# A decoder block on one core: a group's row transfers held until TensorE has no value products, and the value products moved apart

## Chip, core and metric

The kernel runs on one core of one Trainium2 chip. The metric is the device time in microseconds of one execution, from several executions of the same program. Beside it stands one profiled execution with a trace of every engine.

## What is computed

128 sequences of 64 tokens with 128 features go through one decoder block: linear attention with rotary embedding, cross attention to a context, and a layer of eight experts of which each token uses two, beside a shared one.

```python
x = x + attn(layernorm(x), Wq, Wk, Wv, Wo)     # 16 heads of 8; phi = elu + 1, causal sums of k and k v
x = x + cross(layernorm(x), ctx, ctx, mask)    # 16 heads of 8; softmax over 64 keys
x = x + ffn(layernorm(x))                      # below
...
probs = softmax(xn @ gate_w.T)
tk_probs, tk_idx = top_k(probs, 2)
out = swiglu(xf, sWg, sWu, sWd)
for e in range(8):
    out = out + w[:, e:e+1] * swiglu(xf, Wg[e], Wu[e], Wd[e])
```

## The kernel before

The 8192 tokens are 64 tiles of 128 rows, in 16 groups of four tiles. A first phase (to about 545 us of the trace) takes the groups through three stages, a (linear attention), b (cross attention) and c (layer norm, gate, routing), as a software pipeline: `step(s)` works on group `a = s`, `h = s - 1`, `b = s - 2`, `c = s - 3`, `d = s - 4`, and on `f = s + 1`, `e = s + 2` for what is prepared ahead. Every engine has a `step` of its own, written out by hand in the order in which that engine runs it; the loop over s is unrolled, and engines meet only at semaphores. A second phase (to about 645 us) runs the shared expert, and a third one the eight experts over rows gathered by expert.

What TensorE does for one group, with the names that stand in the rows:

- `scores(a, b, j)` (L543, L561, L568), j from 0 to 3: scores of both attentions for two sequences each, into `pair_x` and `pair_y`. ScalarE copies the first ones through a ReLU into `Am` (`a_mask`, L958), VectorE subtracts the maxima of the others into `Ex` (`b_shift`, L1443 and L1447), ScalarE takes the exponential (`b_exp`, L987).
- `a_values(a, j)` (L605) and `b_values(b, j)` (L676): the value products. Each is 64 matmuls of 18 columns with 64 weight loads of 32 columns, from `Am`, and from `ExT`, the transposed `Ex`. `b_probs_T(b, j)` (L659) makes that transpose into `pair_x`, and ScalarE copies it out (`b_probs_evac`, L993), signalling `b_eTd`. The last matmul signals `a_av` or `b_av`.
- `a_k_T` and `a_q_T` (L505, L506): 16 transposes in all of the rotated keys and queries; `a_k_T` waits for `c_read`, which VectorE gives in `c_index` (L1538, `c_base`). `c_norm_T` (L688) transposes the rows that ScalarE normalised in `c_norm` (L905, `c_row`), `a_project` is L485, `c_positions` L708 to L716, `c_logits` L698.

What GpSimd (POOL in the rows) does in a step: four small operations for each reciprocal root (`rsqrt`, L1179 to L1184), `c_variance` (L1189 to L1195), the blocked copies `Qblk` and `Kblk` that scores read (`a_block`, `b_block`, L1200), the rotation's second half `phi` (`a_rope`, L1224), and `c_scatter`: the indirect transfers that write a group's rows, twice each, to the list of the expert chosen (`routed`, L1251). A group has four tiles with two choices, so eight transfers. The first waits for the routing of the group (`tick`, L1170); they signal `c_sc`, which is waited for two groups later and before the experts begin. GpSimd's operations wait in the order in which they are written, so whatever waits holds all that is behind it.

SyncE loads the next group's context (1 MB) once in a step.

## Time and profile before

| | us |
|---|---|
| median of 3 executions | 881.07 |
| lowest and highest | 876.57 and 886.79 |
| the profiled execution's own time | 876.54 |
| span of its trace, first to last instruction | 874.7 |

The profiled execution is 0.5% under the median. 1.8 us lie outside the span. TensorE's mean granted clock is 0.967 of full speed, TensorE is busy for 86% of the span, VectorE for 74%, ScalarE for 67% and GpSimd for 64%. Idle time that the trace can put down to nothing that it shows is called "issue" in the rows.

### The profile page before, as it was taken

To read this page: it belongs to the slowest core of one execution; us is meant where nothing else is said; L and a number is where in the kernel's file an instruction comes from. 1 tells how busy PE (TensorE), PEld (TensorE's weight loads), DVE (VectorE), ACT (ScalarE), POOL (GpSimd) and SP (SyncE) were. 2 spreads that over 40 slices of the span, in tenths; PEclk is the share of its full clock that TensorE was granted. 3 is DMA by queue.
4 is the path that set the end of the run, shared out by engine and by line. 5 is a ranking of instruction groups with operands and counts; after the bars stand their busy time and mean duration, and the time that the engine had idled before them with its cause. 6 is when DMAs were issued, how large, how long until landed. Compare 5 with 4: busy or idle time off the path is not lost.

```text
span 874.7 us, 37321 instructions
## 1 busy us (share of the span) xinstructions
PE 753.4 (86%) x14611; PEld 593.8 (68%) x14611; DVE 649.2 (74%) x1704; ACT 588.5 (67%) x1185; POOL 559.2 (64%) x761
## 2 busy tenths in 40 slices
PE   3688989889988988998898887996899999999880
PEld 2465666666666766666675555885789999998770
DVE  2245788898889988997888897687577777778763
ACT  2466788788879978987887666441366666666540
POOL 5355355878877886798677776358046666665641
PEclk9698999999999999999999998998999999999996
DMA  9301111022122202211220204102123333337756
GB/s 244 90 16 38 52 52 51 28 70 61 40 60 62 67 28 70 60 47 55 61 67 29 76 22 133 56 16 72 47 58 87 87 93 90 89 107 202 217 155 180
DMA packets 96039, 68.55 MB, mean 78 GB/s; under 512 B 9680, under 2 KB 88027, under 8 KB 95872
## 3 DMA queue, kind: packets, MB, share of 16 engines
q1 hardware_dynamic: 84592, 47.95, 20.7%
q0 software_dynamic: 8640, 16.93, 5.8%
q8 instruction: 121, 1.98, 1.0%
q10 hardware_dynamic: 2640, 1.31, 0.5%
q14 instruction: 46, 0.38, 0.2%
HBM read 43.05 MB, written 24.02 MB: 77 GB/s over the span
## 4 chain that ended last, share of the span: by engine, by line
PE 42%; issue 17%; DVE 14%; POOL 10%; ACT 8%; SPq 6%; DMA 2%; POOLq 0%; ACTq 0%; DVEq 0%
POOL mixed L1346 8%; PE pair_x L568 6%; PE pair_x L659 5%; PE bank L676 4%; PE bank L485 4%; ACT Am L958 3%; PE bank L605 3%; PE pair_x L735 2%; PE bank L747 2%; PE pair_y L735 2%; SPq L401 2%; PE bank L505 2%; PE pair_x L543 2%; SPq L404 2%; PE pair_y L561 2%
## 5 line engine op out<-in xcount | busy, mean ns | idle before, releaser
L1346 POOL DMA_INDIRECT mixed<-f_y,f_x x142 | 138.1, 973 | 108.2 <-issue 62.3
L1251 POOL DMA_INDIRECT routed<-c_row,c_idx x128 | 132.5, 1035 | 41.5 <-issue 41.4
L1136 ACT ACTIVATE qk<-pair_x 128x256 f32<-128x256 f32 x142 | 54.7, 385 | 62.4 <-PE pair_x L855 62.4
L873 PEld LDWEIGHTS bank<-Qblk,Am 128*128 128x128 f32 x568 | 84.7, 192 | 16.2 <-issue 5.8
L958 ACT ACTIVATE Am<-pair_x 128x1024 f32<-128x1024 f32 x64 | 65.3, 1020 | 42.1 <-PE pair_x L568 41.8
L1200 POOL TENSOR_TENSOR Kblk<-ctxT,con 128x512 f32<-128x512 f32 x64 | 66.4, 1049 | 40.1 <-PE pair_y L568 30.5
L568 PE MATMUL pair_x<-Qblk,KQ 32*64 32x256 f32 x1024 | 88.0, 407 | 4.6 <-issue 4.6
L873 PE MATMUL bank<-Qblk,Am 128*128 x568 | 88.0, 278 | 1.4 <-DVE Am L1759 0.8
L568 PE MATMUL pair_y<-Kblk,KQ 32*64 32x256 f32 x1024 | 86.5, 408 | 0.0
L1447 DVE TENSOR_TENSOR Ex<-pair_y,mx 128x1024 f32<-128x1024 f32 x64 | 78.4, 1225 | 2.2
L993 ACT COPY ExT<-pair_x 128x1024 f32<-128x1024 f32 x64 | 64.6, 1009 | 22.4 <-PE pair_x L659 21.9
L1754 DVE TENSOR_TENSOR rot<-qk,pair_x 128x256 f32<-128x256 f32 x142 | 59.7, 421 | 26.8 <-ACT qk L1136 26.5
L1443 DVE TENSOR_REDUCE mx<-pair_y 128x16 f32<-128x1024 f32 x64 | 77.2, 1206 | 2.8 <-PE pair_y L568 2.8
L659 PE MATMUL pair_x<-con,Ex 128*128 128x128 f32 x512 | 70.0, 281 | 7.5 <-ACT Am L958 6.7
L987 ACT ACTIVATE Ex<-Ex 128x1024 f32<-128x1024 f32 x64 | 67.3, 1051 | 6.2 <-DVE Ex L1447 6.2
L1200 POOL TENSOR_TENSOR Qblk<-qT,con 128x512 f32<-128x512 f32 x48 | 51.1, 1066 | 27.6 <-DVE qT L1395 27.5
L855 PE MATMUL pair_x<-wup_hi,f_xT_hi 128*128 x142 | 68.1, 480 | 0.3 <-DVE f_xT_lo L1749 0.2
L659 PEld LDWEIGHTS pair_x<-con,Ex 128*128 128x128 f32 x512 | 56.7, 143 | 14.1 <-issue 11.9
L605 PEld LDWEIGHTS bank<-Vblk,Am 128*32 128x32 f32 x4096 | 44.3, 111 | 29.4 <-issue 26.1
L605 PE MATMUL bank<-Vblk,Am 128*32 128x18 f32 x4096 | 52.2, 188 | 12.2 <-issue 9.8
L1141 ACT ACTIVATE f_y<-bank,f_x 128x128 f32<-128x128 f32 x142 | 52.3, 368 | 14.1 <-PE bank L873 6.4
L676 PE MATMUL bank<-Cblk,ExT 128*32 128x18 f32 x4096 | 47.0, 187 | 12.7 <-issue 6.7
(203 smaller groups left out, 2040.2 us busy)
## 6 DMA issues: line engine op xcount, KB each, us to landing
f_x<-routed SPq DMA_DIRECT2D x142, 65.0 KB, 1.9
ctxD<-in_ctx SPq DMA_DIRECT2D x32, 256.0 KB, 4.2
ctxP<-in_ctx SPq DMA_DIRECT2D x16, 256.0 KB, 2.9
maskB<-in_mask_BxS_if SPq DMA_DIRECT2D x16, 256.0 KB, 4.3
Cblk<-mixed SPq DMA_DIRECT2D x16, 256.0 KB, 3.2
Kblk<-mixed SPq DMA_DIRECT2D x16, 256.0 KB, 3.6
block_out<-X SPq DMA_DIRECT2D x11, 256.0 KB
mixed<-f_y,f_x POOLq DMA_INDIRECT x142, 2.4
```

The costliest lines, as they stand in the source:

```text
L568: return pe.matmul(banks[first_bank + q // C][half * T:(half + 1) * T, s * RH * T:(s + 1) * RH * T], stationary[rows, par, (2 * j + s) * T ...
L605: ins = pe.matmul(num[s * T + q:s * T + q + TQ, r // RH, :, r % RH, :], Am[:, j % 2, r // RH, s, r % RH, q:q + TQ], Vblk[:, par, 2 * j + s ...
L659: ins = pe.transpose(banks[s][:, rp * P:(rp + 1) * P], Ex[:, j % 2, rp // 2, s, rp % 2 * 2:rp % 2 * 2 + 2, :] .rearrange("p r n -> p (r n) ...
L676: ins = pe.matmul(banks[B_O][s * T + q:s * T + q + TQ, at:at + 2 * E9], ExT[:, j % 2, s, 2 * i + r, 1 - c, q:q + TQ], Cblk[:, par, 2 * j + ...
L855: ins = pe.matmul(banks[F_UP[n % 2]][:, :], x_part[:, u % 3, :], w_part[:, bass.ds(e, 1), :, :].rearrange("p o m i -> p (o m i)"), start=( ...
L873: ins = pe.matmul(banks[F_O[n % 2]][:, 0:D], f_hT[:, u % 3, c * P:(c + 1) * P], wdn[:, bass.ds(e, 1), c, :].rearrange("p o d -> p (o d)"), ...
L958: act.activation(Am[:, j % 2].rearrange("p i s r n -> p (i s r n)"), pair_x[:, :], ACT.Relu)\
L1200: return pool.tensor_tensor(dst[:, j, :, :, :], both.to_broadcast([P, 2, RH, T]), rows, ALU.mult)
L1251: pool.indirect_dma_start(routed[:, :], bass.IndirectOffsetOnAxis(ap=c_idx[:, par, t, n:n + 1], axis=0), c_row[:, par, t, n, :], None, bou ...
L1346: pool.indirect_dma_start(mixed[:, :], bass.IndirectOffsetOnAxis(ap=f_x[:, u, D + 1:D + 2].bitcast(I32), axis=0), f_y[:, u, :], None, boun ...
L1443: dve.tensor_reduce(mx[:, j % 2, :], scores, AX, ALU.max).then_inc(S["b_mx"], 1)
L1447: dve.tensor_tensor(Ex[:, j % 2].rearrange("p i s r n -> p (i s r) n"), scores, mx[:, j % 2, :].rearrange("p (r o) -> p r o", o=1).to_broa ...
```

## The change

On TensorE, `b_values(b - 1, 2)` moves from the head of the step (ahead of the first scores) to behind `b_probs_T(b - 1, 3)`. `b_values(b, 0)` moves from directly ahead of `b_values(b, 1)` to ahead of `b_probs_T(b, 1)`. `c_norm_T` moves ahead of `a_k_T`. ScalarE's copy of `c_norm_T`'s result moves ahead of `a_norm(e)`.

On GpSimd, the eight transfers of a group are issued one by one, numbered k from 0 to 7. While TensorE still works on stage a or b, the first waits for the second-last `a_values` of the step, 1 to 3 for the last, 4 for `b_values(b - 1, 2)` and 5 to 7 for `b_values(b - 1, 3)` of the next step. The blocks, `a_rope` and `rsqrt(c)` are in another order around them, and more of them stand behind the transfers.

```diff
@@ block.tensor, step
-                if on(b - 1):
-                    b_values(b - 1, 2, odd)
                 scores(a, b, 0, par)
...
                     b_probs_T(b - 1, 3, a, 0)
+                    b_values(b - 1, 2, odd)
...
+                if on(c):
+                    c_norm_T(c, h, odd)
                 if on(f):
                     a_k_T(f, h, d)
                 shared(s, 4)
-                if on(c):
-                    c_norm_T(c, h, odd)
                 if on(b):
+                    b_values(b, 0, par)
                     b_probs_T(b, 1, a, 2)
                 if on(f):
                     a_q_T(f, h, c)
-                if on(b):
-                    b_values(b, 0, par)
@@ block.scalar, step
                     a_mask(a, 2)
+                if on(c):
+                    c_norm_evac(c, odd)
                 if on(e):
                     a_norm(e)
...
-                if on(c):
-                    c_norm_evac(c, odd)
@@ block.gpsimd
+            def values_of_a(a, j):
+                if a in range(GROUPS):
+                    pool.wait_ge(S["a_av"], NP * a + j + 1)
+            def values_of_b(b, j):
+                if b in range(GROUPS):
+                    pool.wait_ge(S["b_av"], NP * b + j + 1)
...
-                if on(d - 1) and (not s_is_last(s - 1)):
-                    c_scatter(d - 1, odd, 2)
+                sent = on(d - 1) and not s_is_last(s - 1)
+                if sent:
+                    values_of_a(a - 1, NP - 1)
+                    for k in range(1, 4):
+                        c_scatter(d - 1, odd, k)
+                if on(a):
+                    a_block(a, 2, par)
+                if sent:
+                    values_of_b(b - 1, 2)
+                    c_scatter(d - 1, odd, 4)
                 if on(e) and (not s_before(s, -1)):
                     rsqrt(e, a_mv, a_rs, a_nm, S['a_ag'], S['a_pw'], S['a_rsd'], S['a_xnd'])
...
-                if on(d - 1) and (not s_is_last(s - 1)):
-                    c_scatter(d - 1, odd, 3)
+                if sent:
+                    values_of_b(b - 1, 3)
+                    for k in range(5, GT * TOP):
+                        c_scatter(d - 1, odd, k)
+                if on(f):
+                    a_rope(f)
+                if on(c):
+                    rsqrt(c, c_mv, c_rs, c_nm, S['c_ag'], S['c_pw'], S['c_rsd'], S['c_xf'])
                 if on(b):
                     b_block(b, 3, par)
...
-                if on(h):
-                    b_block(h, 0, odd)
-                if on(f):
-                    a_rope(f)
-                if on(h):
-                    b_block(h, 1, odd)
-                if on(c):
-                    rsqrt(c, c_mv, c_rs, c_nm, S['c_ag'], S['c_pw'], S['c_rsd'], S['c_xf'])
                 if on(a):
                     a_block(a, 3, par)
                 if on(h):
+                    b_block(h, 0, odd)
+                    b_block(h, 1, odd)
                     b_block(h, 2, odd)
...
-                if not s_is_last(s) and on(d):
-                    c_scatter(d, par, 0)
...
+                if not s_is_last(s) and on(d):
+                    values_of_a(a, 2)
+                    c_scatter(d, par, 0)
                 if on(f):
                     a_block(f, 1, odd)
-                if not s_is_last(s) and on(d):
-                    c_scatter(d, par, 1)
```

TensorE in the middle of a step in the steady part, before: the positions' last matmuls, then the transposes of keys, of the normalised rows, of the probabilities, of the queries, and two value products in a row.

```order
L716 MATMUL bank<-c_sel,ones 128x8 x4
L505 MATMUL bank<-con,rot 128x128 [waits c_read,a_r2,a_r1]
...
L688 MATMUL bank<-con,c_row 128x128 [waits a_x1,c_xf]
L659 MATMUL pair_x<-con,Ex 128x128 [waits a_am,b_e]
L505 MATMUL bank<-con,rot 128x128 [waits c_xfTd,a_r2,a_r1]
...
L676 MATMUL bank<-Cblk,ExT 32x18 [waits b_yd,b_cb,b_eTd]
L676 MATMUL bank<-Cblk,ExT 32x18 x31
L676 MATMUL bank<-Cblk,ExT 32x18 [waits b_eTd]
```

The same place of the changed kernel.

```order
L716 MATMUL bank<-c_sel,ones 128x8 x4
L688 MATMUL bank<-con,c_row 128x128 [waits a_x1,c_xf]
...
L505 MATMUL bank<-con,rot 128x128 [waits c_read,a_r2,a_r1]
...
L676 MATMUL bank<-Cblk,ExT 32x18 [waits b_yd,b_cb,b_eTd]
L676 MATMUL bank<-Cblk,ExT 32x18 x31
L659 MATMUL pair_x<-con,Ex 128x128 [waits a_am,b_e]
...
L505 MATMUL bank<-con,rot 128x128 [waits c_xfTd,a_r2,a_r1]
...
L676 MATMUL bank<-Cblk,ExT 32x18 [waits b_eTd]
```

The first of the two value products now stands ahead of the transposed probabilities of the next pair, 16 transposes away from the second; the normalised rows stand ahead of the keys. (The order counts once a matmul of float32 that is no transpose, where the trace has two rows for it: the 64 matmuls of a value product are 32 here.)

GpSimd from the end of one step into the next, before: all the transfers of a group with the other work between them.

```order
L1170 TENSOR_TENSOR tick<-minus_half 128x1 [waits c_ch,c_tick,c_put,c_idxd]
L1251 DMA routed<-c_row,c_idx 69376x130 x2
L1200 TENSOR_TENSOR Qblk<-qT,con 128x512 [waits a_s,a_ph]
L1251 DMA routed<-c_row,c_idx 69376x130 x4
L1179 TENSOR_TENSOR a_rs<-a_mv,epsilon 128x4 [waits a_xnd,a_ag]
L1180 TENSOR_TENSOR a_nm<-a_mv,minus_one 128x4
L1182 TENSOR_TENSOR a_rs<-a_rs,minus_half 128x4 [waits a_pw]
L1184 TENSOR_TENSOR a_nm<-a_nm,a_rs 128x4 [waits a_pw]
L1200 TENSOR_TENSOR Qblk<-qT,con 128x512 [waits a_s]
L1251 DMA routed<-c_row,c_idx 69376x130 x2
```

The same place of the changed kernel, where lines are numbered two lower (L1249 is the transfer, L1168 the `tick`, L1222 `phi`).

```order
L1168 TENSOR_TENSOR tick<-minus_half 128x1 [waits c_ch,c_put,c_tick,c_idxd,a_av]
L1249 DMA routed<-c_row,c_idx 69376x130
L1198 TENSOR_TENSOR Qblk<-qT,con 128x512 [waits a_s,a_ph]
L1249 DMA routed<-c_row,c_idx 69376x130 [waits a_av]
L1249 DMA routed<-c_row,c_idx 69376x130 x2
L1198 TENSOR_TENSOR Qblk<-qT,con 128x512 [waits a_s]
L1249 DMA routed<-c_row,c_idx 69376x130 [waits b_av]
...
L1182 TENSOR_TENSOR a_nm<-a_nm,a_rs 128x4 [waits a_pw]
L1249 DMA routed<-c_row,c_idx 69376x130 [waits b_av]
L1249 DMA routed<-c_row,c_idx 69376x130 x2
L1222 TENSOR_TENSOR phi<-qk,con 128x128x4 [waits a_kT_ps,a_qkd]
```

Four waits for value products are new, and `phi` stands directly behind the last three transfers.

## Rows read from the trace of the kernel before

**Rows 1.** The page: TensorE's line of busy time, and one DMA queue.

```profile
PE 753.4 (86%) x14611; PEld 593.8 (68%) x14611; DVE 649.2 (74%) x1704; ACT 588.5 (67%) x1185; POOL 559.2 (64%) x761
...
q8 instruction: 121, 1.98, 1.0%
```

**Rows 2.** Busy time by stretch: one of eleven steps from 138.0 to 471.5, and their sum.

```profile
227.80:259.20 31.40, 27.11 (x798) 20.18 (x797) 26.77 (x73) 25.89 (x44) 24.03 (x37) 1.00 0.19 54
...
sum 333.50, PE 298.33 PEld 220.89 DVE 290.57 ACT 282.98 POOL 264.80; mean PE 27.12 PEld 20.08 DVE 26.42 ACT 25.73 POOL 24.07
```

**Rows 3.** Waits from 138.0 to 471.5: total us, times, longest.

```profile
PE bank L505 <- DVE c_base L1538: 10.2, 11, 1.4
PE bank L605 <- issue: 8.8, 12, 1.1
PE bank L676 <- issue: 6.2, 5, 1.7
PE pair_x L568 <- issue: 3.4, 4, 1.0
...
PE pair_y L561 <- issue: 1.0, 1, 1.0
```

**Rows 4.** Timeline of TensorE in the step of 227.8 to 259.2.

```profile
242.61 1.04 PE L659 MATMUL pair_x<-con,Ex 128*128 128x128 f32 x8
...
244.54 0.96 PE L676 MATMUL bank<-Cblk,ExT 128*32 128x18 f32 x90
247.22 0.51 PE L676 MATMUL bank<-Cblk,ExT 128*32 128x18 f32 x38 [1.72 <-issue]
...
251.26 0.31 PE L605 MATMUL bank<-Vblk,Am 128*32 128x18 f32 x13 [1.10 <-issue]
...
253.32 0.96 PE L605 MATMUL bank<-Vblk,Am 128*32 128x18 f32 x64
...
254.80 0.90 PE L676 MATMUL bank<-Cblk,ExT 128*32 128x18 f32 x64
```

**Rows 5.** Timeline of TensorE in the step before the first transfers.

```profile
123.43 1.30 PE L676 MATMUL bank<-Cblk,ExT 128*32 128x18 f32 x128
126.23 0.29 PE L561 MATMUL pair_y<-bias,query 64*128 64x256 bf16 x2 [1.18 <-issue]
```

**Rows 6.** Chain of the end, in order of time, 228 to 262.

```profile
228.40 1.73 PE bank L485 x8
...
230.85 0.37 DVE b_rec L1454
...
240.97 0.17 DVE c_base L1538
...
241.28 0.30 PE bank L505
```

**Rows 7.** Groups of GpSimd, 138.0 to 471.5.

```profile
L1251 POOL DMA_INDIRECT routed<-c_row,c_idx x88 | 91.5, 1039 | 26.7 <-issue 26.7
L1200 POOL TENSOR_TENSOR Kblk<-ctxT,con 128x512 f32<-128x512 f32 x43 | 44.5, 1052 | 20.4 <-PE pair_y L568 16.5 <-DVE ctxT L1436 3.8
```

**Rows 8.** Timeline of GpSimd in that step: first and last root operation of group c.

```profile
234.78 0.21 POOL L1179 TENSOR_TENSOR c_rs<-c_mv,epsilon 128x4 f32<-128x4 f32 x1
...
236.34 0.20 POOL L1184 TENSOR_TENSOR c_nm<-c_nm,c_rs 128x4 f32<-128x4 f32 x1
```

**Rows 9.** Timeline of ScalarE in the same step.

```profile
238.43 1.63 ACT L905 ACTIVATE c_row<-X,c_nm,c_rs 128x128 f32<-128x128 f32 x4
...
243.69 1.01 ACT L993 COPY ExT<-pair_x 128x1024 f32<-128x1024 f32 x1 [0.29 <-PE pair_x L659]
```

**Rows 10.** Timeline of TensorE one step earlier: its last product for group a.

```profile
221.87 0.87 PE L605 MATMUL bank<-Vblk,Am 128*32 128x18 f32 x64
```

**Rows 11.** Timeline near the end of the first phase: GpSimd's roots for stage b, and their user.

```profile
511.89 0.20 POOL L1184 TENSOR_TENSOR b_nm<-b_nm,b_rs 128x4 f32<-128x4 f32 x1
512.78 1.64 ACT L905 ACTIVATE b_xn<-X,b_nm,b_rs 128x128 f32<-128x128 f32 x4
```

More of the change, by code:

```diff
@@ L1239, in c_destination, with c_scatter @@
                 pool.tensor_scalar(c_place[:, :, :], c_place[:, :, :], float(GN), None, ALU.add).then_inc(S["c_next"], 1)
-            def c_scatter(d, par, t):
-                if t == 0:
+            def c_scatter(d, par, k):
+                if k == 0:
                     pool.wait_ge(S["c_idxd"], d + 1)
@@ L1249, in c_scatter @@
                     carry_wait(1).then_inc(S["c_tick"], 1)
-                for n in range(TOP):
-                    pool.indirect_dma_start(routed[:, :], bass.IndirectOffsetOnAxis(ap=c_idx[:, par, t, n:n + 1], axis=0),
-                                            c_row[:, par, t, n, :], None, bounds_check=ROWS - 1, oob_is_err=False)\
-                        .then_inc(c_sc[par], 16)
+                t, n = divmod(k, TOP)
+                pool.indirect_dma_start(routed[:, :], bass.IndirectOffsetOnAxis(ap=c_idx[:, par, t, n:n + 1], axis=0),
+                                        c_row[:, par, t, n, :], None, bounds_check=ROWS - 1, oob_is_err=False)\
+                    .then_inc(c_sc[par], 16)
             def split_shared_weights():
@@ L1275, in step @@
                 odd = 1 - par
-                if on(d - 1) and (not s_is_last(s - 1)):
-                    c_scatter(d - 1, odd, 2)
+                sent = on(d - 1) and not s_is_last(s - 1)
[8 more added lines that the diff above has]
+                    c_scatter(d - 1, odd, 4)
                 if on(e) and (not s_before(s, -1)):
                     rsqrt(e, a_mv, a_rs, a_nm, S['a_ag'], S['a_pw'], S['a_rsd'], S['a_xnd'])
-                if on(a):
-                    a_block(a, 2, par)
                 if s_is_last(s):
@@ L1290, in step @@
                     c_destination(d, par)
-                    for t in range(GT):
-                        c_scatter(d, par, t)
-                if on(h):
-                    b_block(h, 0, odd)
-                if on(f):
-                    a_rope(f)
-                if on(h):
-                    b_block(h, 1, odd)
-                if on(c):
-                    rsqrt(c, c_mv, c_rs, c_nm, S['c_ag'], S['c_pw'], S['c_rsd'], S['c_xf'])
+                    for k in range(GT * TOP):
+                        c_scatter(d, par, k)
                 if on(a):
```

## The prediction

> **What bounds the kernel now.** I read the page first. TensorE is busy for 86% of the span, more than any other engine, with 14611 matmuls and as many weight loads [rows 1]. Then the steps of the first phase, cut from one `a_project` to the next: eleven of them take 333.5 us, 30.3 us each, and in them TensorE is busy for 27.1 us, VectorE for 26.4, ScalarE for 25.7 and GpSimd for 24.1 [rows 2]. So a step has 3.2 us in which TensorE stands still, and no engine has much room. The second and third phase are not touched; the whole question lies in these steps, in the four ahead of them and in the few that follow until the first phase ends.
>
> What does TensorE wait for? By the waits, for `c_base` 10.2 us in 11 steps (ahead of `a_k_T`), and for nothing that the trace shows 8.8 + 6.2 + 3.4 + 1.0 = 19.4 us, 1.8 us a step [rows 3]. That second kind is the one to look at. The timeline of one step shows where it is: inside or right behind value products. The pair `b_values(b, 0)`, `b_values(b, 1)` stops after 90 of its 128 matmuls for 1.72 us, the next product after 51 of 64 for 1.10 us, and the two after that are stretched to 0.96 and 0.90 us without a gap [rows 4], where an undisturbed pair takes 1.30 us, 0.65 a product [rows 5]. (A product alone is written 0.74 us, with the end of its last matmul in it.)
>
> Why there? The queue of TensorE's instructions fetched 121 packets, 1.98 MB, 16 KB each [rows 1]. That is one packet for each 121 matmuls with their loads (14611 / 121). A pair of products, 128 matmuls in 1.30 us, eats more than a whole packet; a step, 798 matmuls in 30.3 us, eats one in 4.6 us. My reading is that the engine runs out of instructions where value products stand close. That the waits are of nothing else fits: the operands of these products are there, since they stop in the middle.
>
> Do the transfers of GpSimd take part? The row against it: in the step before the first transfer, the pair is followed by a gap of 1.18 us all the same [rows 5], and that step's other unexplained gap is shorter. So crowding alone makes most of the stall, and a transfer near it can at most lengthen a fetch. I give the greater part of the gain to the moved products, and little to the held transfers.
>
> A sentence apart: the Trainium skill (Runtime: NRT & Kernel Launch, section Instruction fetch mechanics) says that instructions come in blocks of 16 KiB, 256 instructions, which agrees with the 16 KB a packet here; it also says that a crossing is "mostly hidden" and that fetching is covered by the issue of instructions. By that part the idle time is no fetch and the change would give none of it back; that is the third rival.
>
> **The parts of the change.**
>
> *Value products apart.* From the start of the pair at 244.54 to the end of the last product of group a at 254.28 there are 9.74 us, of them 1.72 + 1.10 = 2.82 idle, so 6.9 us of work; four products stand in it [rows 4]. If supply sets the 9.7 us, the same four products now may use more time for nothing: between the first and the second of them stand the 16 transposes of `b_probs_T(b, 1)` and `a_q_T`, which took 1.93 us (242.61 to 244.54) [rows 4]. Work from the first product to the end of the last is then 6.9 + 1.9 + a wait of 0.3 (below) = 9.1 us. The supply is short by 9.7 - 9.1 = 0.6 us instead of 2.8, a fifth. Beside it, the sixth product `b_values(b - 1, 2)` no longer stands right behind these four. One step in three has its stalls while the context is loaded, and these may not follow the count, so I let a third remain: two thirds of 19.4 are 12.9 us. Bounds: all of it (19.4), and nothing.
>
> Outside the eleven steps the same pair stands in the two steps before them (1.18 us in the row shown [rows 5]) and in the one behind; two thirds of about 3 x 1.2 are 2.4 us.
>
> *`b_values(b, 1)` closer to its operand.* It needs the copy of `b_probs_T(b, 1)`, which began 1.08 us after the transposes began and took 1.01 (242.61, then 243.69 to 244.70) [rows 4, 9], 2.09 us in all. Now only `a_q_T` stands between, so the product can't start before 2.1 us after the transposes start, while TensorE is there after 1.93 less the wait that was in it: 0.2 to 0.4 us of new waiting a step, 0.3 x 14 = 4.2 us at most, counted above for the supply.
>
> *`c_norm_T` ahead of `a_k_T`.* It takes 0.4 us (half of a group of eight transposes of 1.04 less the last one's end [rows 4]) and now lies in the wait for `c_base`, 0.9 us a step [rows 3], if the normalised rows are there. That would be worth 0.4 x 11 = 4.4 us. It cancels the 4.2 us of the part above, and I put both at nothing together. `a_k_T` itself can't start earlier: from the reciprocal behind `b_values(b - 1, 3)` at 230.85 VectorE works without a gap to `c_base`, and `a_k_T` starts at 241.28 [rows 6], 10.4 us later. That stretch stays as it is.
>
> *GpSimd's queue.* A transfer costs 1.04 us and 0.30 before it (91.5 and 26.7 over 88) = 1.34, a block 1.05 [rows 7]. Counted from the end of the last `a_values` (222.74 [rows 10]): before, the roots of group c are ready at 236.54 [rows 8], 13.8 us later, and ScalarE uses them at 238.43 [rows 9], 15.7 us later. Changed: three transfers 4.0 and a block 1.05 end at 5.1; the wait for `b_values(b - 1, 2)` lasts to 5.7 (`b_values(b - 1, 3)` is read at 230.85, 8.1 us after 222.74, and it and the 1.73 us of `a_project` now stand behind [rows 6]); one transfer 1.3, the roots of group e 1.7, three transfers 4.0, `a_rope` 2.1 (two operations of a block's size), the roots of c 1.76 (234.78 to 236.54 [rows 8]): 16.6. So these roots come 0.9 us after ScalarE could take them. ScalarE then ends the rows at 16.6 + 1.6 = 18.2; `a_k_T` started at 241.28, 18.5 us after that same end. So the delay is just inside the slack, the 0.4 us of `c_norm_T` fit in 18.2 to 18.6, and I cost it at nothing; each further 0.1 us of lateness, though, would fall on all 12 steps. The blocks, which waited 16.5 us for scores in 11 steps [rows 7], have room of 1.5 us a step. Behind them the roots of stage b, at the head of the tail steps without stage a, had 512.78 - 512.09 = 0.7 us of slack [rows 11] and get some 2 us of queue ahead; I take +1.5 us there, from 0 to 3.
>
> *What is late next.* Without stalls TensorE's part from `a_k_T` to the end of `b_values(b - 1, 3)` is some 17.8 us (20.9 us less 2.8 idle and 0.3 stretched), and with VectorE's 10.4 the step is 28.2 us. VectorE's own work from `c_base` on is as long: 26.4 us busy [rows 2] less the 10.1 before make 16.3, and with small gaps 17 to 18. So no step can pass below some 28.2 us: at most 2.1 us a step, 23 us in eleven. The forecast (29.1 us) stays above it.
>
> **Sum**, against the profiled execution: 876.5 - 12.9 - 2.4 + 1.5 = 862.7 us. This execution was 0.5% under the median of 881.07; on the scale of the median that is 881.1 x 862.7 / 876.5 = 867 us, 1.6% faster. A measurement of this kernel can tell about 1% from no change.
>
> **The rivals.**
>
> *All stalls go.* 19.4 + 3.6 us less, and 0 in the tail: 853.5 of 876.5, 858 on the median's scale. For it: transfers also leave the crowded stretch. Against: that stretch still holds four products, and steps end at VectorE's pace. 12%.
>
> *The stalls only move.* The same 798 matmuls a step need the same packets; a product at the end of the step moved into the stretch with `a_project`, and the next shortage comes in scores instead. Then 4 us are won of 19.4 and 1.5 lost: 874, on the median's scale 878.5. The row for it is the gap behind the pair in scores [rows 5], not in a product. 17%.
>
> *The idle time is no fetch.* As the skill's page named above has it, fetching would be covered; then the gaps belong to something that the change leaves, and only the tail's 1.5 us and up to 1 us from `b_values(b, 1)`'s operand count: 879, on the median's scale 883. Against it stands the stop after 90 of 128 matmuls with all operands there. 7%. Here, or with the one before, would also fall that transfers are held but come down on other value products.
>
> *Slower: the roots of c come too late.* GpSimd has 8 x 1.34 + 15.4 = 26 us of work in a step of 29, and four new waits. If the waits end later or transfers bunched three in a row cost more than 1.34, all behind them is late: `c_norm`, then `Am` behind it on ScalarE, `c_norm_T` and now `a_k_T` behind it on TensorE. From 18.5 us on (my count is 18.2) each microsecond costs 12. It makes the kernel slower than before from 1.2 us of lateness; with 2 us and the gain kept it would be 862.7 + 24 = 887, on the median's scale 891. 9%.
>
> **How the numbers follow.** Forecast with half to four fifths of the stalls gone, 859 to 872 on the median's scale: 55%. Faster by over 1% is under 872.3: the forecast and all stalls gone, 0.66. Within 1%: the two middle rivals and a rim of the forecast, 0.25. Slower: 0.09. The range takes in all of the forecast, most of the first rival and half of the third: 857 to 882.
>
> **What the changed profile would show.** The same eleven steps at 29.1 us each; idle time by issue inside L605, L676, L568 and L561 of 6 to 7 us instead of 19.4; products near 0.65 to 0.75 us; the wait for `c_base` down to some 0.5 us a step; a wait of L676 for `ExT` of 0.2 to 0.4 us a step; the transfers in a four and a three, none under a value product; the roots of c ready about 0.9 us after ScalarE is free. Wrong would make it: issue idle that stays near 20 us, `c_row` waiting for `c_nm` by over a microsecond, or `Am` late for `b_probs_T`.

## The result, and the profile after

The changed kernel takes 887.19 us (median of 26 runs, 883.15 to 898.78), the kernel before 879.54 us on the same chip (26 runs). The ratio is 1.0099, interval [1.0074, 1.0124]: the change makes the kernel 1% slower, where 1.6% faster was forecast. (The ratio is taken from undisturbed executions alone, so it is not exactly the quotient of the two medians.)

First the page of the changed kernel: the line of busy times, and the queue that fetches instructions (before: [rows 1]).

```profile
PE 758.1 (86%) x14611; PEld 594.9 (67%) x14611; DVE 659.8 (75%) x1704; ACT 588.5 (67%) x1185; POOL 564.8 (64%) x761
...
q8 instruction: 121, 1.98, 1.0%
```

VectorE, whose work the change doesn't touch, is busy for 10.6 us more (649.2 before). Eleven steps of the changed kernel, from one `a_project` to the next (start:end, length, busy time of PE, PEld, DVE, ACT, POOL, granted clock, DMA share, GB/s): a step at full granted clock, a step at 0.95, the sum.

```profile
230.70:261.90 31.20, 27.36 (x810) 20.03 (x798) 28.08 (x73) 26.00 (x45) 24.63 (x36) 1.00 0.19 54
261.90:294.00 32.10, 28.61 (x804) 21.29 (x797) 28.22 (x73) 25.86 (x45) 24.93 (x36) 0.95 0.18 53
...
sum 345.20, PE 306.43 PEld 226.28 DVE 303.16 ACT 285.15 POOL 259.48; mean PE 27.86 PEld 20.57 DVE 27.56 ACT 25.92 POOL 23.59
```

The kernel before, cut at the same places, needs 335.0 us for the same eleven steps. So a step grew from 30.45 to 31.38 us on average, and these 10.2 us are more than the whole difference of the two spans, 882.6 and 874.7 us. The loss lies in the steps, not in the tail or the later phases.

TensorE's waits from 138.0 to 471.5 in the changed kernel (total us, times, longest), against [rows 3]:

```profile
PE bank L688 <- ACT c_row L903: 18.5, 10, 2.0
...
PE pair_y L561 <- DVE Ex L1460: 3.4, 4, 0.9
PE bank L605 <- issue: 2.6, 4, 0.9
...
PE pair_y L561 <- issue: 0.4, 1, 0.4
```

Most of the idle time that the change was to remove is gone: 3.0 us by issue instead of 19.4. In its place stands a wait of `c_norm_T` for the normalised rows, 18.5 us in ten steps (1.9 us in nine of them), and one of the first scores for VectorE. One step of TensorE shows both. The first row is `b_values(b - 1, 3)`; the two products that were a pair before stand at 246.04 and 248.91 and have no stop by issue any more (against [rows 4]); one of the four products of that stretch still stops, for 0.85 us:

```profile
232.67 0.74 PE L676 MATMUL bank<-Cblk,ExT 128*32 128x18 f32 x64
...
244.57 0.66 PE L688 MATMUL bank<-con,c_row 128*128 128x128 f32 x4 [1.93 <-ACT c_row L903]
...
246.04 0.74 PE L676 MATMUL bank<-Cblk,ExT 128*32 128x18 f32 x64
...
248.91 0.74 PE L676 MATMUL bank<-Cblk,ExT 128*32 128x18 f32 x64 [0.23 <-ACT ExT L991]
...
252.93 0.31 PE L605 MATMUL bank<-Vblk,Am 128*32 128x18 f32 x13 [0.85 <-issue]
...
257.29 0.29 PE L561 MATMUL pair_y<-bias,query 64*128 64x256 bf16 x2 [0.65 <-DVE Ex L1460]
...
263.82 0.74 PE L676 MATMUL bank<-Cblk,ExT 128*32 128x18 f32 x64
```

GpSimd in the same step: from transfer 4 to the roots of c [rows 8], and the blocks behind.

```profile
231.63 1.01 POOL L1249 DMA_INDIRECT routed<-c_row,c_idx  x1 [1.88 <-PE bank L676]
...
238.57 2.05 POOL L1222 TENSOR_TENSOR phi<-qk,con 128x512 f32<-128x512 f32 x2
...
242.16 0.61 POOL L1182 TENSOR_TENSOR c_nm<-c_nm,c_rs 128x4 f32<-128x4 f32 x1
242.73 1.04 POOL L1198 TENSOR_TENSOR Kblk<-ctxT,con 128x512 f32<-128x512 f32 x1
...
244.73 3.04 POOL L1198 TENSOR_TENSOR Kblk<-ctxT,con 128x512 f32<-128x512 f32 x3
```

And VectorE in the same step. It begins at the `b_rec` behind `b_values(b - 1, 3)`. The row at 255.92 takes the maximum off the scores of j = 3 (the experiments call the four pairs of sequences j = 0 to 3 "ideas"), and the last row is the next such `b_rec`:

```profile
233.46 0.36 DVE L1467 RECIPROCAL b_rec<-bank 128x32 f32<-128x32 f32 x1 [1.89 <-PE bank L676]
...
238.56 2.12 DVE L1510 TENSOR_TENSOR c_hit<-c_t,c_min 128x32 f32<-128x32 f32 x1
...
244.82 1.02 DVE L1552 TENSOR_TENSOR c_hit<-c_pick,c_pos 128x64 f32<-128x64 f32 x1
...
250.51 0.35 DVE L1467 RECIPROCAL b_rec<-bank 128x32 f32<-128x32 f32 x1
...
255.92 1.22 DVE L1460 TENSOR_TENSOR Ex<-pair_y,mx 128x1024 f32<-128x1024 f32 x1
...
264.61 0.36 DVE L1467 RECIPROCAL b_rec<-bank 128x32 f32<-128x32 f32 x1 [1.88 <-PE bank L676]
```

These rows hold the explanation. After 233.46 VectorE has no wait: it works 23.7 us on end, to 257.14. TensorE's scores of the next step wait for that and start at 257.29. From VectorE's end it takes 7.5 us until the next `b_rec` at 264.61, which waits for the end of `b_values(b - 1, 3)` (263.82 + 0.74). 23.7 + 7.5 = 31.2 us is the step. Two VectorE operations of some 0.2 us each stand there with 2.12 and 1.02 us; the first ends as GpSimd's `phi` does (238.57 + 2.05), the second as the block of 244.73 begins its second third.

### The profile page after: what moved, and what is told of

Same layout as the page of the kernel before. It is cut to its first block, busy times and chain, and to the rows that moved or that the text cites. A ratio compares the mean times of both kernels' runs of the same rounds, so it can differ in the third digit from the quotient of the medians.

```text
span 882.6 us, 37322 instructions
## 1 busy us (share of the span) xinstructions
PE 758.1 (86%) x14611; PEld 594.9 (67%) x14611; DVE 659.8 (75%) x1704; ACT 588.5 (67%) x1185; POOL 564.8 (64%) x761
## 4 chain that ended last, share of the span: by engine, by line
PE 35%; POOL 20%; issue 17%; ACT 11%; DVE 8%; SPq 4%; DMA 3%; POOLq 0%; ACTq 0%; DVEq 0%
POOL mixed L1359 8%; PE pair_x L659 5%; PE pair_x L568 4%; POOL routed L1249 4%; PE bank L676 4%; ACT Am L956 3%; POOL phi L1222 2%; PE pair_x L735 2%; ACT c_row L903 2%; PE pair_y L735 2%; ACT ExT L991 2%; PE bank L485 2%; PE bank L747 2%; PE pair_y L561 2%; PE bank L605 1%
## 5 line engine op out<-in xcount | busy, mean ns | idle before, releaser
L1249 POOL DMA_INDIRECT routed<-c_row,c_idx x128 | 130.0, 1016 | 69.8 <-issue 41.0
L568 PE MATMUL pair_x<-Qblk,KQ 32*64 32x256 f32 x1024 | 84.8, 406 | 0.0
L956 ACT ACTIVATE Am<-pair_x 128x1024 f32<-128x1024 f32 x64 | 65.0, 1016 | 22.2 <-PE pair_x L568 21.7
L1198 POOL TENSOR_TENSOR Qblk<-qT,con 128x512 f32<-128x512 f32 x48 | 53.2, 1112 | 22.7 <-DVE qT L1408 22.1
L1222 POOL TENSOR_TENSOR phi<-qk,con 128x512 f32<-128x512 f32 x32 | 35.9, 1148 | 36.6 <-ACT qk L923 36.4
L676 PEld LDWEIGHTS bank<-Cblk,ExT 128*32 128x32 f32 x4096 | 43.1, 114 | 22.3 <-ACT ExT L991 11.9
L605 PEld LDWEIGHTS bank<-Vblk,Am 128*32 128x32 f32 x4096 | 42.1, 110 | 22.3 <-issue 19.4
```

Source lines behind the costliest of these rows:

```text
L568: return pe.matmul(banks[first_bank + q // C][half * T:(half + 1) * T, s * RH * T:(s + 1) * RH * T], stationary[rows, par, (2 * j + s) * T ...
L676: ins = pe.matmul(banks[B_O][s * T + q:s * T + q + TQ, at:at + 2 * E9], ExT[:, j % 2, s, 2 * i + r, 1 - c, q:q + TQ], Cblk[:, par, 2 * j + ...
L956: act.activation(Am[:, j % 2].rearrange("p i s r n -> p (i s r n)"), pair_x[:, :], ACT.Relu)\
L1198: return pool.tensor_tensor(dst[:, j, :, :, :], both.to_broadcast([P, 2, RH, T]), rows, ALU.mult)
L1249: pool.indirect_dma_start(routed[:, :], bass.IndirectOffsetOnAxis(ap=c_idx[:, par, t, n:n + 1], axis=0), c_row[:, par, t, n, :], None, bou ...
```

## The experiments

Each ratio is against the kernel before, timed beside it on the same chip. There were three chips, on which the kernel before takes 873.32, 874.97 and 878.01 us, so ratios are to be compared and not the times. In the code extracts, ` ...` and `...` mark what is left out, and some `if` lines are left out too.

**TensorE's and ScalarE's part alone.** All edits to TensorE and ScalarE; GpSimd's program is that of before.

```
 tensor, scalar: as in the change
-gpsimd: holds, transfers, blocks, roots of the change
+gpsimd: as before
```

> TensorE's and ScalarE's order of the change, GpSimd's order of before (no held transfers). Theory (the moved products end the unexplained idle of TensorE, and the loss comes only from GpSimd's new order, which makes the roots of group c late): faster than before by 10 to 20 us, idle by issue in the products a third or less of before's 20 us, and next to no wait of ScalarE's c_row for c_nm. Rival (ahead of a_k_T the transposes c_norm_T are on the path whatever GpSimd does): within 3 us of before, with c_norm_T waiting for c_row about as long as in the changed kernel, 1.6 us a step. Second rival (it takes the held transfers to end the idle): idle by issue stays over 12 us.

876.75 us, ratio 1.0048 [1.0025, 1.0072]: half of the loss, though GpSimd is left alone. The trace doesn't show that half in the eleven steps: they last 30.31 us on average, 30.45 before, and the profiled execution (872.62 us) is 4 us under this run's median. The idle by issue is low here too (6.6 us from 138.0 to 471.5, of which 3.6 in L605), so the held transfers aren't needed for the greater part of that. TensorE's timeline at the head of a step, which shows what binds:

```profile
249.74 0.29 PE L561 MATMUL pair_y<-bias,query 64*128 64x256 bf16 x2 [0.54 <-DVE Ex L1445]
...
253.68 0.94 PE L676 MATMUL bank<-Cblk,ExT 128*32 128x18 f32 x64
...
256.48 0.74 PE L676 MATMUL bank<-Cblk,ExT 128*32 128x18 f32 x64
```

The scores wait for VectorE, and `b_values(b - 1, 2)` (253.68), which before filled that wait, now comes after it, between VectorE's end and the next `b_rec` (257.27).

**GpSimd's part alone.** The reverse.

```
 gpsimd: as in the change
-tensor, scalar: order of the change
+tensor, scalar: as before
```

> GpSimd's order and held transfers of the change, TensorE and ScalarE as before. Theory (late roots of group c cost; without the moved products the unexplained idle stays): slower than before by 5 to 20 us, c_row waiting for c_nm by over a microsecond a step, idle by issue still 12 to 20 us. Rival (transfers under value products make the idle): idle by issue falls under 8 us although the products stand as before.

885.8 us, ratio 1.0136 [1.0104, 1.0169]. With the products where they were, the issue idle falls from 19.4 to 5.3 + 3.6 + 1.7 + 0.8 = 11.4 us: neither the 12 to 20 of the one theory nor the under 8 of the other. TensorE also waits longer for VectorE here, so this doesn't tell whether a transfer lengthens a stop. The wait for `c_base` grew from 10.2 us [rows 3] to 18.9; VectorE's `c_hit` that leads to it is the one that is stretched:

```profile
PE bank L505 <- DVE c_base L1553: 18.9, 11, 2.7
```

```profile
240.24 1.40 DVE L1512 TENSOR_TENSOR c_hit<-c_t,c_min 128x32 f32<-128x32 f32 x1
```

**No holds.** The change without its waits for value products.

```
             def values_of_a(a, j):
-                pool.wait_ge(S["a_av"], NP * a + j + 1)
+                pass
```

(and the same in `values_of_b`)

> The changed kernel without its waits of GpSimd for value products; all orders as changed. Theory A (the four waits make the roots late): the roots come about 2 us earlier, c_row no longer waits, the time falls to 860 to 870. Theory B (the place of the roots behind the eight transfers and a_rope does, waits or not): c_row still waits for c_nm by 0.5 us or more a step, and the time stays within 5 us of the changed kernel's.

914.54 us, ratio 1.0475 [1.0434, 1.0517]. I had not expected so much. TensorE isn't short of instructions (1.6 us by issue in L605): it waits for VectorE's `X`. Its waits:

```profile
PE bank L688 <- DVE X L1433: 22.1, 10, 2.4
```

And one step, VectorE first, then GpSimd:

```profile
242.58 0.96 DVE L1509 TENSOR_TENSOR c_hit<-c_hit,con 128x32 f32<-128x32 f32 x1
...
244.58 0.96 DVE L1522 TENSOR_TENSOR c_sel<-c_pick 128x32 bf16<-128x32 f32 x1
245.47 2.11 DVE L1394 TENSOR_TENSOR rot<-qk,con 128x1024 f32<-128x1024 f32 x1
```

```profile
243.46 3.03 POOL L1198 TENSOR_TENSOR Kblk<-ctxT,con 128x512 f32<-128x512 f32 x3
```

Here the five blocks run from 241.46 to 246.45, under VectorE's selection and rotation, and four of its operations are stretched there (to 0.96, 0.74, 0.96 and 2.11 us). So by this trace the holds do serve, but by moving the blocks off that chain; that was not tried apart.

**Roots first.** `a_rope` and the roots of c ahead of the last hold and transfers 5 to 7.

```
+                a_rope(f); rsqrt(c, ...)
                 values_of_b(b - 1, 3)
                 for k in range(5, GT * TOP): c_scatter(d - 1, odd, k)
-                a_rope(f); rsqrt(c, ...)
```

> The changed kernel with a_rope and the roots of group c ahead of transfers 5 to 7 (and of their wait), all else as changed. Theory (only the lateness of these roots takes back the gain): c_row's wait for c_nm gone, TensorE's wait for c_row with it, steps of 29 us instead of 31.5, 15 to 25 us faster than the changed kernel, 8 to 18 us faster than before. Rival (GpSimd's whole queue is the loop that sets the step, so that transfers put behind push the blocks and the roots of stage b instead): still 883 us or more, with a new wait of TensorE for b_xn or for a block.

957.25 us, ratio 1.0964 [1.0929, 1.1]. The roots are ready at 245.03, but `c_norm` writes a ring of two, and waits until the eight transfers of the group two back have landed: its rows begin at 252.93. ScalarE's waits, a piece of the chain of the end, and VectorE:

```profile
ACT c_row L903 <- DMA routed<-c_row,c_idx: 42.8, 8, 6.4
```

```profile
248.87 4.03 DMA routed<-c_row,c_idx
```

```profile
250.63 4.34 DVE L1552 TENSOR_TENSOR c_hit<-c_pick,c_pos 128x64 f32<-128x64 f32 x1
```

The last transfer of the group lands 4.03 us after its issue begins, and `c_row` follows only then. VectorE's `c_hit` fell under the blocks from 249.85 to 254.87, five in a row, and took 4.34 us. So the roots of c can't simply be drawn ahead.

**One product apart.** The kernel before with one move.

```
                 if on(b):
+                    b_values(b, 0, par)
                     b_probs_T(b, 1, a, 2)
                 if on(f):
                     a_q_T(f, h, c)
-                if on(b):
-                    b_values(b, 0, par)
```

> The kernel before with one move on TensorE: b_values(b, 0) stands ahead of b_probs_T(b, 1), so the value products of ideas 0 and 1 are no longer side by side; b_values(b - 1, 2) stays at the head of the step. Theory A (a loop binds: VectorE from b_rec to Ex of idea 3, 22.3 us without a gap, then TensorE from the scores to b_values of idea 3, 7.3 us, 29.6 us in all; idle time outside it costs nothing): the steps become even at 29.6 to 29.8 us against a mean of 30.45, the steps of 30 to 31.5 us go, and the time falls by 5 to 10 us. Theory B (the idle of TensorE's sequencer itself is what a step pays, wherever it lies): the idle goes from two thirds of the places, about 13 us off. Theory C (the even spacing brings nothing, GpSimd's order sets the steps): within 2 us of before.

866.25 us, ratio 0.9905 [0.9873, 0.9937]: faster than both. The steps last 29.6 us on average, as the loop of 29.6 in the expectation has it, but not in its parts: not 22.3 us of VectorE without a gap and 7.3 of TensorE, but 21.6 of work, a gap of 0.93 in nearly every step, in which VectorE waits for TensorE, and 6.9. TensorE's waits:

```profile
PE bank L605 <- issue: 2.8, 3, 1.1
PE pair_y L561 <- DVE Ex L1446: 2.1, 5, 0.4
PE bank L676 <- issue: 1.7, 5, 0.4
```

This one move takes the idle by issue from 19.4 us to some 5. Of these 14 us, 8.7 reach the time (874.97 to 866.25).

**The fourth product early.** The same, and `b_values(b - 1, 3)` ahead of `a_project`.

```
-                    a_project(f, h)
                     b_values(b - 1, 3, odd)
+                    a_project(f, h)
```

> The kernel of the run before this one, with b_values(b - 1, 3) moved ahead of a_project as well. Theory A (the loop through VectorE and b_values of idea 3): the product no longer waits for a_project's 1.9 us, but ScalarE's copy of ExT ends only some 1.1 us after the transposes, so 0.8 to 1.6 us leave the loop; if nothing else is late, the steps fall to 28.4 to 29.0 us and the time by another 8 to 14 us. Theory B (TensorE's or ScalarE's own work is the next bound, or a_project's products reach the rotation late): steps at 29.5 us or more, within 4 us of the run before this one.

883.35 us, ratio 1.0115 [1.0059, 1.017]. TensorE stops for the copy of `ExT` 1.1 us in each step, and the second scores come later by more than the product came earlier. The first row is TensorE's, the second VectorE's, which had no such wait before:

```profile
PE bank L676 <- ACT ExT L992: 13.5, 21, 1.1
```

```profile
DVE mx L1442 <- PE pair_y L568: 13.0, 11, 1.3
```

**Two kernels with `b_values(b - 1, 2)` back at the head.** One is the first experiment (GpSimd as before), the other the change itself with all its holds; the edit is the same.

```
+                if on(b - 1):
+                    b_values(b - 1, 2, odd)
                 scores(a, b, 0, par)
 ...
                     b_probs_T(b - 1, 3, a, 0)
-                    b_values(b - 1, 2, odd)
```

> TensorE and ScalarE in the order of the change, GpSimd in the order before, and b_values(b - 1, 2) back at the head of the step, where it was. Against the run that has TensorE's and ScalarE's part alone (876.75 us, even steps of 30.3 us), this prices the move of that one product. Theory A (the move put the 0.7 to 0.9 us of the product into the loop between VectorE's Ex of idea 3 and b_rec): steps of 29.6 us, 867 to 870 us. Theory B (the early place of c_norm_T is what costs, by its wait for the roots of c): steps stay at 30.3 us and the time at 875 to 878.

867.57 us, ratio 0.9912 [0.9876, 0.9949], against 1.0048 with the product moved.

> The changed kernel, its holds and GpSimd's order as they are, with b_values(b - 1, 2) back at the head of the step. In the changed kernel and in the one with four transfers in the tail, c_nm ended 11.1 us after the hold on that product was released, and c_norm_T waited for it. Theory A (two costs of one move: the product went into the loop of VectorE and TensorE, and its hold put off transfer 4, the roots of a, transfers 5 to 7, phi and the roots of c behind it): with the product back, the roots of c come 2 to 4 us earlier, the wait of c_norm_T for c_row falls from 21.0 us to under 5, the steps fall from 31.4 to 29.6 to 30.2 us and the time to 866 to 872 us. Theory B (GpSimd's order costs by holding VectorE, 10.7 us more busy time of VectorE than before): the wait falls, but the steps stay at 30.4 us or more and the time at 874 to 880 us.

873.01 us, ratio 0.9923 [0.9887, 0.9959], against 1.0099 for the change. This is the decisive pair: 1.4% and 1.8% hang on the place of one product of 0.7 us, in the second kernel together with the hold that follows it. In the second kernel transfer 4 isn't held any more, and the roots of c come at 237.42, 11.3 us after it, as in the change (231.63 to 242.77, 11.1 us):

```profile
226.11 1.01 POOL L1250 DMA_INDIRECT routed<-c_row,c_idx  x1 [0.17 <-issue]
...
236.70 0.72 POOL L1183 TENSOR_TENSOR c_nm<-c_nm,c_rs 128x4 f32<-128x4 f32 x1
```

The wait for `c_row` fell to 11.5 us, though, not to under 5. It no longer shows in the steps (29.85 us): VectorE's stretch has no gap meanwhile. The pair shows a second thing: with the product at the head, GpSimd's holds and order cost next to nothing (0.9923 against 0.9912, not to be told apart).

**Four transfers in the tail.** The change, transfers 1 to 3 unheld at the end of the step before.

```
-                    values_of_a(a - 1, NP - 1)
-                    for k in range(1, 4): c_scatter(d - 1, odd, k)
 ...
                     a_block(f, 1, odd)
+                    for k in range(1, 4): c_scatter(d, par, k)
```

> The changed kernel with transfers 1, 2 and 3 of a group taken from the start of the next step, behind a_values, and put unheld at the end of the step that issued transfer 0; transfers 4 and 5 to 7 keep their semaphores. The roots of c then come some 4 us earlier. Theory A (what GpSimd's part of the change costs, some 10 us, is that the roots of c come late, since c_norm_T's wait for c_row was 21.0 us in all): that wait falls below 6 us and the time to 876 to 880 us, although three transfers are again where TensorE computes and up to 0.5 us of idle a step may come back. Theory B (it costs by holding VectorE, with phi and the blocks in a row): the wait falls, but VectorE's stretched lines stay and the time is 883 us or more.

885.37 us, ratio 1.0134 [1.0079, 1.019]; no change. The wait for `c_row` stayed (18.6 us), since transfer 4 still stands at its hold:

```profile
229.54 1.01 POOL L1249 DMA_INDIRECT routed<-c_row,c_idx  x1 [2.33 <-PE bank L676]
...
240.06 0.61 POOL L1182 TENSOR_TENSOR c_nm<-c_nm,c_rs 128x4 f32<-128x4 f32 x1
```

So it doesn't tell the two theories apart as it was meant to; it shows only that the transfers ahead of the hold have room.

**Without the hold of transfer 4.**

```
-                    values_of_b(b - 1, 2)
                     c_scatter(d - 1, odd, 4)
```

> The changed kernel without the one semaphore ahead of transfer 4 (b_values(b - 1, 2)); TensorE's order and the other holds stay, so the transfer follows transfers 1 to 3 and Qblk at once. Theory A (the roots of c are late because GpSimd stands at that hold): the roots of a go ahead, the hold on b_values(b - 1, 3) takes some of the time back, the roots of c come 1 to 2 us earlier, the wait for c_row falls below 12 us and the steps to 30.4 to 31.0 us, 876 to 882 us in all. Theory B (the hold only takes up time that GpSimd has): no change, 885 to 889 us.

878.67 us, ratio 1.001 [0.9984, 1.0035]: 0.9% better than the change, with the product left where the change has it. The wait for `c_row` is 11.4 us and VectorE's stretch 22.9 us instead of 23.8. Its rows say which operation gives that back: under `phi` the `c_hit` of 2.12 us takes 1.38, under the blocks it still takes 1.02.

```profile
232.06 1.38 DVE L1509 TENSOR_TENSOR c_hit<-c_t,c_min 128x32 f32<-128x32 f32 x1
...
237.59 1.02 DVE L1551 TENSOR_TENSOR c_hit<-c_pick,c_pos 128x64 f32<-128x64 f32 x1
```

Only one of its eleven steps has a granted clock under 1.00, where the changed kernel has five.

**Blocks in a row.** The kernel of 867.57 us with `b_block(h, 0)` and `b_block(h, 1)` moved behind `a_block(a, 3)`.

```
-                b_block(h, 0, odd); a_rope(f); b_block(h, 1, odd)
+                a_rope(f)
                 rsqrt(c, ...)
                 a_block(a, 3, par)
+                b_block(h, 0, odd); b_block(h, 1, odd)
                 b_block(h, 2, odd)
```

> The kernel with TensorE's and ScalarE's part of the change and b_values(b - 1, 2) at the head (867.57 us), whose GpSimd has the order before, with one move on GpSimd: b_block(h, 0) and b_block(h, 1) go behind a_block(a, 3), in a row with b_block(h, 2), as the change has them; no transfer is moved. The roots of c come earlier by it, so no wait for them can be the cause of a loss. Theory A (several GpSimd operations in a row hold VectorE, whose chain is on the loop): some VectorE operation is stretched by 0.4 to 1 us a step and the time grows by 3 to 10 us. Theory B (holding VectorE costs nothing here): within 2 us of 867.6.

876.3 us, ratio 0.9975 [0.9945, 1.0006], against 0.9912: most of the gain is lost without a transfer moved or a root delayed. VectorE under GpSimd's blocks of 238.64:

```profile
238.77 0.97 DVE L1495 TENSOR_TENSOR c_hit<-c_hit,con 128x32 f32<-128x32 f32 x1
...
239.99 0.74 DVE L1497 TENSOR_TENSOR c_pick<-con,c_m 128x32 f32<-128x32 f32 x1
```

**Statistics early.** The kernel of 866.25 us with 1.25 us of VectorE's work moved out of the stretch ahead of the scores, into its wait ahead of `b_divide(b, 0)` (and a wait for two early groups, which the new order needs).

```
+                    a_statistics(s + 3)
                     b_divide(b, 0)
 ...
-                    a_statistics(s + 3)
                     b_shift(b, 3)
```

> The kernel with only b_values(b, 0) apart (866.25 us, steps of 29.6 us), and one move on VectorE: a_statistics(s + 3), 1.25 us, whose result nobody needs soon, goes from ahead of the shift of idea 3 to ahead of b_divide(b, 0), where VectorE waits 0.93 us for TensorE. Theory A (the loop through VectorE sets the step): 0.9 to 1.2 us leave it, the steps fall to 28.4 to 28.9 us and the time to 850 to 858 us. Theory B (TensorE or ScalarE is the next bound at once): steps of 29.3 us or more, within 4 us of 866.

866.69 us, ratio 0.9882 [0.9841, 0.9922]. It is the lowest ratio, but not to be told from 0.9905, and not the 8 to 16 us that the loop alone would give. The scores' wait for VectorE is gone; instead VectorE now waits for TensorE:

```profile
DVE ctxT L1437 <- PE bank L639: 10.8, 11, 2.3
```

So at 29.6 us a second limit stands right beside the first: TensorE's own work of 27 us with its short waits for `c_base` (8.4 us in eleven steps), `Am` (7.5) and `ExT` (3.6). This shows that my 29.6 us loop alone isn't the whole floor.

**All together.** The step from one `b_rec` behind `b_values(b - 1, 3)` to the next, worked out from the timelines: VectorE's work from there to the end of `Ex` of idea 3, the gaps in it, and the time from that end to the next such `b_rec`. Every number is a median of its own over the same eight steps of a kernel, so a row need not add up.

```
kernel                     VectorE  gaps  rest  step   ratio
before                      21.9    0.4   7.4   30.75  1
changed                     23.8    0.3   7.7   31.6   1.0099
TensorE's part              22.2    0.2   7.7   30.3   1.0048
GpSimd's part               23.0    0.7   8.2   31.7   1.0136
no holds                    24.7    1.4   7.9   34.0   1.0475
roots first                 25.3    3.5   7.7   36.2   1.0964
one product apart           21.6    0.9   6.9   29.4   0.9905
fourth product early        22.4    2.2   6.5   30.9   1.0115
first, product at head      21.9    0.6   7.0   29.6   0.9912
change, product at head     22.9    0.0   7.0   29.85  0.9923
four in the tail            23.8    0.3   7.7   31.7   1.0134
without hold of transfer 4  22.9    0.0   7.7   30.6   1.001
blocks in a row             23.2    0.0   6.6   30.5   0.9975
statistics early            21.5    0.5   7.6   29.9   0.9882
```

In the two pairs that differ in the place of the product, the rest is 7.0 us with it at the head and 7.7 with it moved. Over the whole table the rest doesn't tell where the product stands: before (7.4), in GpSimd's part (8.2) and with the statistics early (7.6) TensorE is late for other reasons, in the first two the stops by issue among them. VectorE's work is 22.9 us and more wherever GpSimd has the order of the change or its blocks in a row.

## Why the prediction was wrong

*What bounds the kernel now.* Right that the idle time by issue belongs to crowded value products: it went from 19.4 to 3.0 us, more than the two thirds that I counted. That the held transfers have little part in it holds only for the greater part: TensorE's order alone leaves 5 to 8 us, the order of GpSimd besides 2 to 4, and GpSimd's part alone took 19.4 to 11.4.

The third rival, that the idle is no fetch, falls, and the trace of the kernel before says it directly. Count TensorE's matmuls and weight loads in the order of their start. From 138.0 to 471.5 there are 23 stops by issue, and at each the number begun so far is 193 more than a multiple of 256. In 22 of the 23 TensorE goes on 1.25 to 1.61 us after a packet of the instruction queue has ended (at the stop of 1.72 us the packet runs from 245.00 to 245.96, and the next matmul starts at 247.22). So a pair of products, 128 matmuls with their loads, uses up exactly one packet, and not "more than a whole" one.

By the rule of the Trainium skill (Runtime: NRT & Kernel Launch, Instruction fetch mechanics), that a crossing is mostly hidden, these gaps would have stayed. Two thirds of the 69 crossings in these steps are indeed hidden; those in crowded products are not. The trace differs there, and the measurement decides.

*What is late next* is the step that failed. I took a step's floor as 28.2 us, from one path: VectorE to `c_base`, TensorE from `a_k_T` on. I went on adding VectorE's "own work from `c_base` on" as 17 to 18 us in parallel to TensorE, and didn't follow it to where TensorE waits for it: at the first scores of the next step. That path is 22.8 us of VectorE and 6.7 of TensorE, 29.5 us, in the kernel before as well. The forecast step, 29.1 us, was below it. Hence idle time was not worth its length: before, the four steps without a visible stall in this path last some 29.6 us, the mean 30.45, so 0.9 us of the 1.8 a step could be won (29.55 and its parts, 22.83 and 6.72, are worked out from the timeline of one such step). The kernel with one product apart has just this step. That its parts are others (a gap of 0.93 us in VectorE's stretch) and that taking 1.25 us out of it gave nothing more says that 29.6 us is where two limits meet, and the agreement to a tenth is in part luck.

*The parts of the change.* I said that the sixth product no longer stands behind the crowded four, and put no price on where it went. Before, it ran in TensorE's slack while VectorE still shifted idea 3; moved, it stands between VectorE's end and the next `b_rec`: 7.47 us there instead of 6.72, +0.75 us a step. This uses up most of what was won, and bringing it back turns both kernels to 0.991 and 0.992.

*GpSimd's queue.* Two things. The roots of c: I counted 16.6 us after the end of the last `a_values`; they came 18.5 us after it (224.31 to 242.77), since transfer 4 began at 7.3 us instead of 5.7. It waits for the moved product. Transfers 1 and 5, first behind a wait, also had 0.63 and 0.54 us of issue ahead of them where I counted 0.30. TensorE's wait for `c_row` is this, and `c_row` waiting for `c_nm` by over a microsecond (16.4 us in ten steps) is a sign of being wrong that I had named. But my price, 12 us for each microsecond beyond 18.5, was wrong as well: while `c_norm_T` waits, VectorE goes on without a gap, so such a step isn't longer by the wait. What goes with the wait is the clock. In the step of 261.9, in windows of 2 us (columns as above), TensorE stands for 1.94 us and the granted clock falls to 0.50, that is 1.2 GHz, and comes back by 282:

```profile
274.00:276.00 2.00, 0.28 (x3) 0.29 (x4) 1.90 (x12) 1.99 (x5) 2.00 (x3) 1.00 0.87 233
276.00:278.00 2.00, 2.00 (x48) 1.64 (x50) 1.97 (x4) 2.00 (x5) 2.00 (x3) 0.70 0.49 158
278.00:280.00 2.00, 2.00 (x51) 1.96 (x44) 1.93 (x4) 0.59 (x2) 1.76 (x5) 0.50 0.06 19
```

Five of the eleven steps from 107.1 on have a mean clock of 0.95 and last 32.0 to 32.2 us, against 31.1 to 31.2 of the full ones between them; before, all eleven are at 1.00. Four of the five have this wait, the fifth has two waits of 1.11 and 0.96 us close together. That the waits bring the clock down is argued from what stands side by side: five steps have a wait as long and keep their clock. In the two kernels where the wait for `c_row` is some 1.15 us (product at the head, and no hold of transfer 4), one of eighteen steps with it loses the clock.

The other thing I didn't see at all: GpSimd's order decides when VectorE is held. Its groups from 138.0 to 471.5, of the changed kernel:

```profile
L1510 DVE TENSOR_TENSOR c_hit<-c_t,c_min 128x32 f32<-128x32 f32 x11 | 20.7, 1882 | 0.4
L1552 DVE TENSOR_TENSOR c_hit<-c_pick,c_pos 128x64 f32<-128x64 f32 x11 | 10.4, 949 | 0.0
```

Before they took 4.1 and 2.5 us. VectorE's own `Qblk`, held before, gives some back (21.7 to 13.3 us over the whole trace). Net it is +0.85 us a step in VectorE's stretch, 22.83 to 23.68 between two steps without a gap.

The terms, a step: -0.9 for the stalls, +0.75 for the product, +0.85 for the held VectorE, +0.4 for the clock (five steps of eleven by 0.9), together +1.1 us. Measured is +0.93 over the eleven steps and +1.14 without the first of them, in which no transfer stands yet (30.47 to 31.61). The place of the product and the stalls have an experiment of their own. The held VectorE has it in part: without the hold of transfer 4 it falls by 0.74 us, all of it in the `c_hit` under `phi`, and the time by 0.9%; the blocks in a row cost 0.6% in another kernel. The terms don't simply add up elsewhere: GpSimd's part cost 1.4% with TensorE as before, 0.5% with TensorE's part of the change and 0.1% with the product back at the head. Why it is so dear with TensorE as before stays open.

`c_norm_T` ahead of `a_k_T` at nothing was about right for the order by itself: the kernel with it, at 0.9912, is no better than the one without, at 0.9905. In the changed kernel the wait for `c_base` fell to 1.0 us in all, but because `c_norm_T` now waits ahead of it.

*The rivals.* The slower rival named late roots of c, which came, but with a price that wasn't theirs. The tail's +1.5 us was not found: from the end of the eleven steps to the first expert's matmul it takes 191.7 us (452.3 to 644.0), and 191.3 before (442.4 to 633.7).

## What to carry to other kernels

Before an idle gap is priced, follow each engine that works without a gap through the step to the place where another one waits for it: the gap is worth only what it exceeds that loop by. An instruction that is moved out of a crowded place needs a slack place on that loop, and the first place to ask about is where it stood: it may have been free there. A wait added to a queue is priced by what stands behind it and by whom the freed order now blocks, not by its own length.

## What the runs showed of the hardware

- A short VectorE operation with two inputs can be held while GpSimd works in SBUF, for as long as GpSimd's operation lasts, and through several in a row: 0.2 us became 2.12 (under two `phi` operations), 0.96 (under a block) and 4.34 us (under five blocks). The Trainium skill (SBUF — State Buffer, SBUF: two separate sides) calls the shared port pair "an exclusive lock, not a bandwidth split"; the traces agree.
- TensorE stops for its own instructions: in the kernel before, all 23 stops by issue in eleven steps lie a multiple of 256 instructions apart, and 22 of them end 1.25 to 1.61 us after an instruction packet has ended. TensorE's order alone takes most of them away: with 128 matmuls of value products broken in two, 20 us of idle became 5 to 8 in five kernels, with the same 121 packets.
- In four of nine steps with a wait of 1.9 us in an otherwise busy stretch, TensorE's granted clock then fell from 2.4 to 1.2 GHz for some 3 us; in the other five, with a wait as long, it did not.
- The last indirect transfer of a group took 4.03 us from the start of its issue to its landing with the roots first (3.9 to 5.9 us in the other steps of the first phase that its chain shows). A tile that is written again two groups later waits for it.
